# Sandwich of linear and windowed attention: smaller array tiles for the linear scores, the transposes and the shift by DMA

## The diff under test

- Linear attention: scores and outputs are made in chunks of 64 rows (`CHUNK`). The mask and the masked scores have half the columns; beside the state of the past tiles stands a second one, of the tile's first chunk alone (its values lie in a new tile `la_va`), and the second chunk takes both.
- The transposes of q, k and of the probabilities take 64 rows by 128 columns at a time, the two row halves into two banks; q and k share one tile `qk_cols`.
- The FFN's shifted half, the row that wraps from tile to tile, and the unshifted half are moved by five DMAs of the SyncE queue; the matmuls and both copies go.
- Squares for the norms are written into `qk_rows`, before the rope rows overwrite them, and `qk_sq` goes. `probs` is kept twice, `h2_rows` once per layer. The score mask is held once and broadcast.
- The tables of start times and of bank holding times are new throughout (not shown).

```diff
-        room = sb("room", [P, 4608])
+        room = sb("room", [P, 2560])
         la_qexp = room[:, 0:512].rearrange("p (s q) -> p s q", s=SLOTS)
-        la_sm = room[:, 512:4608].rearrange("p (a g s q) -> p a g s q", a=2, g=GROUPS, s=SLOTS)
+        la_sm = room[:, 512:2560].rearrange("p (a g s q) -> p a g s q", a=2, g=GROUPS, s=SLOTS)
...
+        qk_cols = per_layer("qk_cols", [P, PAIRS, KPAD + 2 * P])
...
-        probs = per_layer("probs", [P, HEADS, P])
+        probs = per_layer("probs", [P, 2, HEADS, P])
...
-        h2_rows = sb("h2_rows", [P, NT, D])
+        h2_rows = per_layer("h2_rows", [P, NT, D])
...
+                def shift(st):
+
+                    to, of, done = h2_rows[st.l], x_att[st.l], sh_moved.of(st)
+                    sp.wait_ge(*dve_wo.at(st.of("wo", NT - 1)))
+                    sp.wait_ge(*pe_h2t.at(st, back=1))
+                    for first, rows in ((0, 112), (112, 15)):
+                        sp.dma_start(to[first + 1:first + rows + 1, :, DH:D],
+                                     of[first:first + rows, :, DH:D]).then_inc(done, 16)
+                    sp.dma_start(to[0:1, 1:NT, DH:D], of[P - 1:P, 0:NT - 1, DH:D]).then_inc(done, 16)
+                    sp.dma_start(to[0:1, 0, DH:D], qk_cols[st.l][0:1, 0, 0:DH]).then_inc(done, 16)
+                    sp.dma_start(to[:, :, 0:DH], of[:, :, 0:DH]).then_inc(done, 16)
...
-                    if j > 0:
-                        pe.wait_ge(*act_av.at(st.of("av", j - 1)))
+                    pe.wait_ge(*act_av.at(st))
+                    pe.matmul(to[:, P:2 * P], la_phi[:, j, D:2 * D], la_va[:, j, :], start=True, stop=True,
+                              skip_group_check=True)
                     for past in range(j):
-                        pe.matmul(to[:, 3 * P:4 * P], la_phi[:, past, D:2 * D], la_v[:, past, :], start=False,
+                        pe.matmul(to[:, 3 * P:4 * P], la_phi[:, past, D:2 * D], la_v[:, past, :], start=(past == 0),
                                   stop=(past == j - 1), skip_group_check=True)
                     pe.transpose(to[:, 2 * P:3 * P], la_phi[:, j, D:2 * D], ident).then_inc(pe_ak.of(st), 1)
...
                         rows = slice(32 * g, 32 * g + 32)
-                        pe.matmul(to[g][:, :], la_qk_cols[rows, a, P:2 * P],
-                                  la_qexp[rows, :, :].rearrange("p s q -> p (s q)"),
-                                  start=True, stop=True).then_inc(pe_as.of(st), 1)
+                        for c in range(CHUNKS):
+                            own = slice(c * CHUNK, (c + 1) * CHUNK)
+                            mm = pe.matmul(to[g][own, 0:SLOTS * CHUNK], la_qk_cols[rows, a, P + c * CHUNK:P + (c + 1) * CHUNK],
+                                           la_qexp[rows, :, own], start=True, stop=True)
+                        mm.then_inc(pe_as.of(st), 1)
 
                 def out_linear(st, banks):
 
                     j, a = st.j, st.j % 2
-                    to = take(banks, 0)
+                    to = [take(banks, c) for c in range(CHUNKS)]
                     if j > 0:
-                        pe.matmul(to[:, 0:P], la_state[:, a, :], la_qk_cols[:, a, 0:P], start=True, stop=False,
-                                  skip_group_check=True)
+                        for c in range(CHUNKS):
+                            pe.matmul(to[c][:, 0:CHUNK], la_state[:, a, 1, :], la_qk_cols[:, a, c * CHUNK:(c + 1) * CHUNK],
+                                      start=True, stop=False, skip_group_check=True)
+                    pe.matmul(to[1][:, 0:CHUNK], la_state[:, a, 0, :], la_qk_cols[:, a, CHUNK:P], start=(j == 0),
+                              stop=False, skip_group_check=True)
                     pe.wait_ge(*act_slots.at(st))
                     for sl in range(SLOTS):
                         for g in range(GROUPS):
                             if sl == 0:
                                 pe.wait_ge(*dve_sm.at(st, g + 1))
-                            mm = pe.matmul(to[32 * g:32 * g + 32, 0:P], la_vslot[:, a, g * SLOTS + sl, :],
-                                           la_sm[:, a, g, sl, :], start=(j == 0 and sl == 0), stop=(sl == SLOTS - 1),
-                                           skip_group_check=True)
+                            for c in range(CHUNKS):
+                                own = slice(c * CHUNK, (c + 1) * CHUNK)
+                                mm = pe.matmul(to[c][32 * g:32 * g + 32, 0:CHUNK], la_vslot[own, a, g * SLOTS + sl, :],
+                                               la_sm[own, a, g, sl, :], start=(j == 0 and c == 0 and sl == 0),
+                                               stop=(sl == SLOTS - 1), skip_group_check=True)
                     mm.then_inc(pe_ao.of(st), 1)
...
                 def qkt(st, banks):
 
                     a = st.j % 2
+                    to = [take(banks, half) for half in range(2)]
                     for n, w in enumerate((1, 0)):
-                        to = take(banks, n)
                         pe.wait_ge(*pool_qk.at(st, 2 + 2 * n))
                         for c in range(PAIRS):
-                            mm = pe.transpose(to[:, c * P:(c + 1) * P], qk_rows[st.l][:, a, w, c * P:(c + 1) * P], ident)
-                        mm.then_inc(pe_qkt.of(st), 1)
+                            for half in range(2):
+                                rows, at = slice(half * WIN, (half + 1) * WIN), (n * PAIRS + c) * WIN
+                                mm = pe.transpose(to[half][:, at:at + WIN], qk_rows[st.l][rows, a, w, c * P:(c + 1) * P],
+                                                  ident[rows, rows])
+                                if n == 1 and c == PAIRS - 1:
+                                    mm.then_inc(pe_qkt.of(st), 1)
...
+                            mask = mask_h[rows, min(2 * j + w, 1), :].unsqueeze(1).to_broadcast([DH, PAIRS, P])
+                            pe.matmul(to[half][w * WIN:(w + 1) * WIN, :], ident_h[rows, rows], mask, start=True,
+                                      stop=False, skip_group_check=True)
...
                 def turn_probs(st, banks):
 
-                    for half in range(2):
-                        to = take(banks, half)
-                        pe.wait_ge(*pool_p.at(st, 1 + half))
-                        for c in range(PAIRS):
-                            mm = pe.transpose(to[:, c * P:(c + 1) * P], probs[st.l][:, half * PAIRS + c, :], ident)
-                        mm.then_inc(pe_pt.of(st), 1)
+                    to = [take(banks, w) for w in range(2)]
+                    for n in range(HEADS):
+                        if n % PAIRS == 0:
+                            pe.wait_ge(*pool_p.at(st, 1 + n // PAIRS))
+                        for w in range(2):
+                            rows = slice(w * WIN, (w + 1) * WIN)
+                            mm = pe.transpose(to[w][:, n * WIN:(n + 1) * WIN], probs[st.l][rows, st.j % 2, n, :], ident[rows, rows])
+                            if n == HEADS - 1:
+                                mm.then_inc(pe_pt.of(st), 1)
...
-                def shift(st, banks):
-
-                    to = take(banks, 0)
-                    pe.wait_ge(*dve_wo.at(st.of("wo", NT - 1)))
-                    pe.matmul(to[:, 0:NT * DH], cst("shift"), x_att[st.l][:, :, DH:D], start=True, stop=True)
-                    pe.matmul(to[0:1, DH:NT * DH], ident[:, P - 1:P], x_att[st.l][:, 0:NT - 1, DH:D],
-                              start=False, stop=True, skip_group_check=True).then_inc(pe_sh.of(st), 1)
...
+                    act.wait_ge(*pe_ak.at(st, back=NT))
+                    copy(la_va[0:CHUNK, st.j, :], bank[b[0]][0:CHUNK, 2 * D:3 * D]).then_inc(act_av.of(st), 1)
...
-                    copy(y_cols[:, st.j * P:(st.j + 1) * P], bank[b[0]][:, 0:P]).then_inc(act_ao.of(st), 1)
+                    for c in range(CHUNKS):
+                        at = st.j * P + c * CHUNK
+                        copy(y_cols[:, at:at + CHUNK], bank[b[c]][:, 0:CHUNK]).then_inc(act_ao.of(st), 1)
...
-                    act.wait_ge(*dve_ss.at(st, 1, back=1))
+                    act.wait_ge(*pe_qkt.at(st, back=2))
                     for w in range(2):
                         act.wait_ge(*pe_qkv.at(st, w + 1))
-                        act.activation(qk_sq[st.l][:, w * INNER:(w + 1) * INNER], bank[b[w]][:, :],
+                        act.activation(qk_rows[st.l][:, st.j % 2, w, :], bank[b[w]][:, :],
...
-                    act.wait_ge(*pe_pt.at(st, back=1))
+                    act.wait_ge(*pe_pt.at(st, back=2))
...
                 def probs_turned(st, b):
                     act.wait_ge(*pe_o.at(st, back=1))
-                    for half in range(2):
-                        act.wait_ge(*pe_pt.at(st, 1 + half))
-                        copy(probs_t[st.l][:, half * PAIRS:(half + 1) * PAIRS, :],
-                             pair_of(bank[b[half]][:, :])).then_inc(act_pt.of(st), 1)
+                    for w in range(2):
```

(145 more changed lines are left out.)

89 lines of the change are left out of this document (33 added, 56 removed), and 30 rows, old and new, of tables (HOLD, TIMES).

## The computation

```python
x = x + layernorm(linear_attention(layernorm(x)))   # 16 heads of 8; RoPE, phi = elu + 1, causal, then Wo
x = x + layernorm(local_layers(layernorm(x)))       # two layers, below

def step(carry, qkv):                               # linear attention, row by row
    K_sum, KV = K_sum + k_t, KV + k_t[..., :, None] * v_t[..., None, :]
    return (K_sum, KV), einsum(q_t, KV) / maximum(einsum(q_t, K_sum), EPS)

def layer(x):                                       # 8 heads of 64, window 64
    h = shift_token(x)                              # columns 64..127 come from the row before
    q, k, v = split(h @ wqkv)
    q, k = rotary_xpos(l2norm(q) * qs, l2norm(k) * ks)
    x = x + local_attention(q, k, v) @ wo           # a window sees itself and the window before
    h = layernorm(shift_token(x)) * lg + lb
    a, g = split(h @ w1 + b1)
    return x + (a * gelu(g)) @ w2 + b2
```

## Baseline

| | before |
|---|---|
| time, median of 3 runs | 1705.12 us (1704.47 to 1707.81) |
| the profiled execution's own time | 1707.91 us |
| its span | 1706.1 us |
| TensorE busy | 1559.7 us (91%) |
| its weight loads | 1112.5 us (65%) |
| VectorE busy | 1406.6 us (82%) |
| ScalarE busy | 1356.4 us (80%) |
| GpSimd busy | 1134.6 us (67%) |
| granted TensorE clock, mean | 0.978 |

### Its profile

How to read it: one execution, slowest core, us unless ns; L and a number is a source line. 1 busy time by engine, 2 the same in 40 slices (tenths; PEclk the granted TensorE clock), 3 DMA queues, 4 the chain that set the end, 5 groups by cost and what they waited for, 6 DMA issues and landing times.

```text
span 1706.1 us, 51348 instructions
## 1 busy us (share of the span) xinstructions
PE 1559.7 (91%) x18300; PEld 1112.5 (65%) x18300; DVE 1406.6 (82%) x3894; ACT 1356.4 (80%) x4279; POOL 1134.6 (67%) x1173
## 2 busy tenths in 40 slices
PE   4787899999999999999999999999999999998875
PEld 2464666767767676766767676676767667666643
DVE  4767888889898888989888888988888898888472
ACT  3365788897989888798888889798988979788773
POOL 2364767777776777767676777777677777667452
PEclk9788999999999999999999999999999999999996
DMA  4000110011111101101110111111110111111011
GB/s 129 17 20 17 30 26 18 24 30 36 30 36 36 36 14 30 42 24 42 30 36 21 35 31 29 36 29 36 36 31 20 30 30 36 30 36 30 20 29 32
DMA packets 57851, 54.40 MB, mean 32 GB/s; under 512 B 7508, under 2 KB 42496, under 8 KB 57472
## 3 DMA queue, kind: packets, MB, share of 16 engines
q1 hardware_dynamic: 57600, 51.12, 11.7%
HBM read 13.35 MB, written 8.39 MB: 13 GB/s over the span
## 4 chain that ended last, share of the span: by engine, by line
PE 46%; ACT 22%; DVE 16%; issue 9%; POOL 6%; DMA 0%; SPq 0%; POOLq 0%; DVEq 0%; ACTq 0%
ACT probs L958 8%; PE bank L717 6%; PE bank L729 4%; PE bank L668 4%; PE bank L774 4%; PE bank L684 4%; PE bank L785 4%; PE bank L758 4%; PE bank L746 4%; DVE qk_rows L1192 3%; DVE qk_tmp L1195 3%; PE bank L814 3%; ACT probs_t L849 3%; PE bank L826 2%; ACT h_cols L849 2%
## 5 line engine op out<-in xcount | busy, mean ns | idle before, releaser
L1390 POOL TENSOR_TENSOR qk_rows<-qk_rows,qk_tmp 128x512 f32<-128x512 f32 x256 | 328.3, 1282 | 145.1 <-DVE qk_tmp L1195 145.0
L958 ACT ACTIVATE probs<-bank,s_low 128x128 f32<-128x128 f32 x1024 | 359.9, 388 | 10.6 <-DVE s_low L1207 9.4
L1403 POOL TENSOR_TENSOR probs<-probs,s_rden 128x512 f32<-128x512 f32 x256 | 260.8, 1040 | 146.2 <-DVE s_rden L1216 146.2
L1393 POOL TENSOR_TENSOR qk_rows<-qk_rows,qk_rnorm 128x512 f32<-128x512 f32 x256 | 267.6, 1045 | 84.7 <-DVE qk_rnorm L1179 73.4
L717 PE MATMUL bank<-wqkv_sb,h_cols 128*128 128x512 f16 x1152 | 277.6, 385 | 9.8 <-DVE qk_tmp L1195 5.0
L958 ACT ACTIVATION_READ_ACCUMULATOR probs<-bank,s_low 128x1 f32 x1024 | 234.6, 229 | 0.0
L717 PEld LDWEIGHTS bank<-wqkv_sb,h_cols 128*128 128x128 f16 x1152 | 105.8, 99 | 155.5 <-issue 29.4
L849 ACT ACTIVATE probs_t<-bank 128x512 f32<-128x512 f32 x256 | 143.6, 613 | 73.8 <-PE bank L758 73.7
L1145 DVE TENSOR_TENSOR room<-bank,const 128x512 f32<-128x512 f32 x256 | 158.8, 682 | 30.7 <-PE bank L668 29.7
L1192 DVE TENSOR_TENSOR qk_rows<-bank,rope 128x512 f32<-128x512 f32 x256 | 175.1, 684 | 7.8 <-POOL qk_rows L1393 5.1
L1164 DVE TENSOR_REDUCE qk_sum<-qk_sq 128x16 f32<-128x1024 f32 x128 | 154.6, 1208 | 28.4 <-ACT qk_sq L917 28.2
(11 more groups left out here) (156 smaller groups left out, 3507.4 us busy)
## 6 DMA issues: line engine op xcount, KB each, us to landing
v_even<-v_rows SPq DMA_DIRECT2D x224, 128.0 KB, 2.3
x_in<-in_L_attn_x SPq DMA_DIRECT2D x16, 256.0 KB, 3.6
kept_rows<-x_in SPq DMA_DIRECT2D x16, 256.0 KB, 2.7
x_back<-kept_rows SPq DMA_DIRECT2D x16, 256.0 KB, 3.0
out<-x_back SPq DMA_DIRECT2D x16, 256.0 KB, 2.5
qk_rows<-in_constants SPq DMA_DIRECT2D x1, 1024.0 KB
hidden<-in_L_ffn_wqkv SPq DMA_DIRECT2D x1, 768.0 KB
qk_rows<-in_L_ffn_wqkv SPq DMA_DIRECT2D x1, 768.0 KB
```

What stands on the lines that cost most here:

```text
L958: act.activation(probs[st.l][:, n, :], bank[b[half]][:, c * P:(c + 1) * P], ACT.Exp, bias=s_low[st.l][:, a, n:n + 1], accum_out=s_sum[st.l ...
L1390: pool.tensor_tensor(rows(w), rows(w), qk_tmp[l][:, w, :], ALU.add).then_inc(pool_qk.of(st), 1)
L1393: pool.tensor_tensor(heads64(rows(w)), heads64(rows(w)), qk_rnorm[l][:, a, w * HEADS:(w + 1) * HEADS].unsqueeze(2).to_broadcast([P, HEADS, ...
L1403: pool.tensor_tensor(probs[l][:, mine, :], probs[l][:, mine, :], s_rden[l][:, a, mine].unsqueeze(2).to_broadcast([P, PAIRS, P]), ALU.mult) ...
```

## A guess before measuring

TensorE was taken as the bound of the 1706.1 us span: turns -128, linear scores -32, shift matmuls -30, linear output +45, chunk sums and state product +20, together -125 us; +25 given back, so 1605 us, range 1545 to 1680.

## Timing with the edit

Slower: a run takes 2.1% more time than it did.

The changed kernel takes 1742.39 us (median of 4 runs, 1739.35 to 1742.64) against 1704.96 us before (median of 4 runs, one more than in the table of the section on the time before): a ratio of 1.021, with a 95% interval of 1.019 to 1.023. The profiled execution has a span of 1740.5 us. TensorE is busy for less time, as forecast, and the kernel is slower.

A forecast was written before the change was run, and what follows sets the result against it.

The forecast's parts named there:

- The premise: Whole kernel: TensorE, 90% or more busy in nearly every slice, bounds the time, so the change is priced in TensorE time.
- The turns: Transposes of q, k and probabilities in overlapping row pairs: 0.5 us less for each of 256, -128 us.
- Linear attention: Linear attention on TensorE in chunks: scores -32 us, output +45 us, chunk sums and second state product +20 us.
- The scores: Linear attention's score matmuls: half the streamed columns, 0.5 us less in each of 64 steps, -32 us.
- The output: Linear attention's output: twice the matmuls, records hardly closer than the scores', 0.6 to 0.8 us more a step, +45 us.
- The chunk sums and state products: Linear attention on TensorE: chunk sums and the second state product add 20 us.
- waits on other engines: VectorE and ScalarE stay near 1350-1370 us; they and semaphore hops give back 25 us of the gain.
- The likeliest way to be slower: Shift's in-order DMA queue waits delay value copies, row-pair transposes do not overlap; TensorE gains only 30 us: 1740 us; slower 0.09.

## Afterwards

### Why the prediction was wrong

The prediction said 1605 us, faster, by adding up TensorE's work; the kernel takes 1742.39 us, 2.1% more than before.

- **The premise failed: TensorE did not set the time.** The prediction read slices of 90% and more busy as the bound and took each microsecond of TensorE work as one of time. With one of the three passes of two projections left out, the kernel before lost 86 us of TensorE's busy time and 13 us of time (1707.1 to 1694.4 us). One reason that the rows allow: a record of 64 columns lasts 230 ns while the next can start some 10 ns after it, so a wait that is shorter than that tail counts as busy.
- **The turns: right on the engine, nearly nothing on the path.** The prediction took 128 us off. The two groups of transposes are busy for 195 instead of 286 us, 91 us less. Putting full transposes back, in the changed kernel with its output normalization moved, cost 52 us of TensorE's busy time and 7 us of time (1720.75 to 1727.83 us).
- **Linear attention: half right, with the sign of one term wrong.** The scores fell from 74.9 to 46.0 us, nearly as forecast (-32). The output was to cost 45 us more because records were thought to start no closer than 25 ns; 64 of them take 0.86 us, that is about 10 ns apart, and the group fell from 79.0 to 57.7 us. The chunk sums and state products, taken as +20 us, are 85 us where 21 us stood before, +64. TensorE's busy time was to fall by 125 us in all and fell by 64.
- **The idle time was mis-sized, and this made the sign.** The prediction gave back 25 us for waits on other engines. TensorE's idle time rose by 99 us, from 146 to 245: more than the 64 us by which its busy time fell, and 98.7 - 64.3 = 34.4 us is the longer span.
- **The main cause of the slowdown: one normalization in a bad place.** The new order tables put VectorE's normalization of the output, four operations of 128x128 on SBUF, beside back-to-back work of GpSimd. They take 3.7 to 4.5 us a batch there instead of 1.1, each one ending some 0.08 us after an operation of GpSimd does. In the batch that was followed, all eight PSUM banks were taken then, the sum of squares stood behind it on VectorE, ScalarE's copies of q and k behind that sum, and TensorE stood for 3 to 4 us a batch; then its clock was at half for 3.4 to 6.8 us. With it moved some 20 us later in VectorE's order table, the kernel takes 1720.75 us, 22 of the 37 us less, and half clock falls from 75 to 27 us. The move freed it in eight of the first twelve batches: these take 97.6 us each, no more than the 97.9 us of the kernel before. In the other four it still takes 3.0 us, TensorE waits 2.5 us behind it, and a batch takes 101.6 us. So by the traces this normalization accounts for nearly all of the slowdown; by a run, for 22 us of it. Held for 2.5 us where the kernel before had it, it went with some 0.5 us more a batch, which points to its place and not to the hold alone.
- **Not the cause: the shift by DMA.** The likeliest way to be slower was said to be SyncE's queue and transposes that do not overlap, at 1740 us. The time came out right and the mechanism wrong: with the shift left out altogether the changed kernel still took 1733.68 us, and the transposes do overlap.
- **Still open: what sets the pace of about 97.6 us a batch, and so why less work on TensorE gained nothing.** With the normalization moved, cutting busy time by 87 us on TensorE, 90 us on VectorE or 44 us on ScalarE gained 21, 27 and 17 us. So none of the three alone is the bound, and GpSimd's work was cut in no run. What remains in the trace in every batch are waits of about 1 us, most of them for a bank that a copy frees late: turns of the probabilities for the copy of q and k 12.6 us in ten batches, the FFN's transpose for the linear output's copy 11.4 us. That a loop of steps in fixed orders through eight banks sets the pace agrees with all of this, but it was only argued. The same code under the old orders, with places chosen for the shift and for a second bank, took 1820.74 us, 78 us more than under its own, so how well an order fits can weigh more than the 64 us of TensorE's busy time that the change saves.

The Trainium skill bears on the held normalization: its page GPSIMD Engine Reference, section 1, states that GpSimd shares its SBUF interfaces with VectorE and contends there with VectorE's instructions in a two-port mode or with two SBUF inputs. The trace agrees: the same kind of operation with its input in PSUM took 399 to 411 ns, though it ran beside GpSimd's 128x512 work in 14 of 16 batches, and the one on SBUF took 336 to 1427 ns. The Trainium skill's page VectorE: DVE Perf Modes, section "Mode 2×_2P", describes that mode as one tensor read through both ports, each taking one half, and names an even outermost dimension among its conditions, but not neighbouring elements. That fits the measurement that a walk in strides of 64 elements was held as well (940 ns mean), though no run shows which mode it ran in.

### What to carry to other kernels

A busy share near 100% on a pipelined engine is no proof that it is the bound; leave out a known piece of its work first and see whether the time follows. When work on one engine shrinks in a kernel with fixed orders, ask which buffers its successors free and where a slow operation of another engine now stands in the queue in front of those copies. Place VectorE's SBUF-to-SBUF normalizations away from long stretches of GpSimd's work, or where the queue behind them can wait; after a move, look at every batch, since orders of several batches shift against each other.

### What the hardware showed that was not expected

- Matmul records in 64x32 array tiles started about 10 ns apart (64 in 0.86 us, the last 0.21 us long).
- VectorE's normalization of 128x128 float32 on SBUF, where it met a 128x512 operation of GpSimd, was held to that operation's end: 1076 ns at the median in the changed kernel instead of 342. Walked in strides of 64 it was held as well, 1126 ns at the median. A GpSimd operation on four columns a partition, 1.02 us long, did not hold it.
- A stand of 3 to 4 us of TensorE was followed by 3.4 to 6.8 us at 1.2 GHz, about once a batch; in the kernel with the normalization moved, three of the four stands of 2.5 us behind a held one were, too.
